# Programs of their own for the last two of 32 sequences in an attention and expert kernel

**Profiler page.** One profiled execution on the slowest core, in us unless ns is written; L12 is line 12 of the kernel. 1 busy time (PEld: TensorE's weight loads), 2 busy tenths in 40 slices (PEclk: granted clock), 3 DMA queues, 4 the chain that ended last, 5 costly groups with the idle time before them and its releaser, 6 DMA issues.

```text
span 506.9 us, 15266 instructions
## 1 busy us (share of the span) xinstructions
PE 470.8 (93%) x5250; PEld 367.4 (72%) x5250; DVE 424.0 (84%) x1111; ACT 396.4 (78%) x1062; POOL 347.1 (68%) x563
## 2 busy tenths in 40 slices
PE   2448799999999999999999999999999999999995
PEld 1326577787788787777878878778878888777753
DVE  4998669888989889888898988988889998888821
ACT  3655668888888888888888888888888888887773
POOL 7363737877777877777777777787777777755443
PEclk9999979999999999999999999999999999999998
DMA  4674745546556665654655666555556666651000
GB/s 124 170 168 97 192 128 133 143 125 166 139 133 152 157 161 135 160 143 114 160 149 136 155 162 157 146 140 149 139 127 155 147 153 157 150 135 32 14 14 22
DMA packets 64273, 67.66 MB, mean 133 GB/s; under 512 B 6828, under 2 KB 59180, under 8 KB 59484
## 3 DMA queue, kind: packets, MB, share of 16 engines
q1 hardware_dynamic: 64196, 66.68, 53.0%
HBM read 44.90 MB, written 21.23 MB: 130 GB/s over the span
## 4 chain that ended last, share of the span: by engine, by line
PE 84%; DMA 4%; DVE 3%; ACT 2%; issue 2%; SPq 2%; POOL 1%; POOLq 0%; DVEq 0%; ACTq 0%
PE m L852 21%; PE oT_ps L918 17%; PE scoreT_ps L895 12%; PE score_ps L877 11%; PE score_ps L872 5%; PE scoreT_ps L899 5%; PE m L960 3%; PE m L1003 3%; PE m L1021 3%; DMA qstack<-mT 2%; PE m L933 2%; PE m L1028 1%; DMA scratch<-parts 1%; PE m L969 1%; DVE qstack L720 1%
## 5 line engine op out<-in xcount | busy, mean ns | idle before, releaser
L636 DVE TENSOR_REDUCE negmax<-score_ps 128x2 f32<-128x512 f32 (+1 forms) x384 | 249.7, 677 | 40.9 <-PE score_ps L877 36.5
L510 ACT ACTIVATE probs<-scoreT_ps 128x512 f32<-128x512 f32 x384 | 216.9, 603 | 67.5 <-PE scoreT_ps L895 47.1
L406 POOL TENSOR_TENSOR fours<-lower,upper 128x512 f32<-128x512 f32 x64 | 81.7, 1277 | 51.7 <-ACT upper L560 51.5
L852 PE MATMUL m<-we_hl,xnT_hl 128*128 128x512 f32 x384 | 113.3, 417 | 0.0
L877 PE MATMUL score_ps<-kstack,qstack 123*128 123x256 bf16 x512 | 100.8, 279 | 5.8 <-DVE negmax L636 5.5
L895 PE MATMUL scoreT_ps<-qstack,kstack 123*128 123x256 bf16 x512 | 99.1, 276 | 5.3 <-DMA qstack<-mT 4.5
L918 PE MATMUL oT_ps<-probs,vaug 128*32 128x256 f32 (+1 forms) x2048 | 98.0, 332 | 0.2 <-ACT probs L510 0.2
L560 ACT ACTIVATE upper<-m,weight 128x128 f32<-128x128 f32 x256 | 73.1, 375 | 9.3 <-PE m L852 9.3
L918 PEld LDWEIGHTS oT_ps<-probs,vaug 128*32 128x32 f32 x2048 | 57.8, 110 | 30.1 <-issue 1.7
L852 PEld LDWEIGHTS m<-we_hl,xnT_hl 128*128 128x128 f32 x384 | 65.4, 191 | 9.1
L373 POOL TENSOR_TENSOR parts<-rest,parts 128x256 bf16<-128x256 f32 x60 | 40.1, 690 | 31.7 <-ACT parts L539 31.7
(11 more groups left out here) (83 smaller groups left out, 653.9 us busy)
## 6 DMA issues: line engine op xcount, KB each, us to landing
kstack<-scratch SPq DMA_DIRECT2D x93, 192.0 KB
scratch<-parts SPq DMA_DIRECT2D x64, 192.0 KB, 2.3
qstack<-scratch SPq DMA_DIRECT2D x62, 192.0 KB
qstack<-scratch SPq DMA_DIRECT2D x31, 256.0 KB
x_sb<-in_x SPq DMA_DIRECT2D x32, 128.0 KB, 2.3
scratch<-parts SPq DMA_DIRECT2D x32, 128.0 KB, 1.9
out<-out_sb SPq DMA_DIRECT2D x32, 128.0 KB, 3.3
qstack<-mT SPq DMA_DIRECT2D x64, 8.0 KB, 2.0
```

The costliest lines, as they stand in the source:

```text
L406: g.tensor_tensor(fours[:, :, q, :], lower[:, :, q, :], upper[:, :, q, :], ALU.add).then_inc(pool_sum, 1)
L510: a.activation(o, i, ACT.Exp, scale=SCALE).then_inc(act_exp, 1)
L636: v.tensor_reduce(o, score_ps[n % 2][:].rearrange("p (h k) -> p h k", h=w), axis=AX.X, op=ALU.max, negate=True).then_inc(dve_max, 1)
L852: ins = tn.matmul(o, l, r, start=first, stop=l is low)
```

**Starting point.**

- time, median of 3 runs: 509.58 us (509.15 to 509.74)
- profiled execution: its own time, and its span: 508.7 us, 506.9 us
- TensorE busy (matmul): 470.8 us, 93%
- VectorE, ScalarE, GpSimd busy: 424.0, 396.4, 347.1 us (84%, 78%, 68%)
- chain that ended last: TensorE 84%, DMA 4%, VectorE 3%, ScalarE 2%
- busy tenths of TensorE, last five of 40 slices: 9 9 9 9 5
- the same of VectorE: 8 8 8 2 1

**Reference program.**

```python
def attn(x, Wq, bq, Wk, bk, Wv, bv, Wo, bo):      # 16 heads of 8
    q, k, v = (heads(x @ W.T + b) for W, b in ((Wq, bq), (Wk, bk), (Wv, bv)))
    scores = jnp.einsum('bhqd,bhkd->bhqk', q, k) / math.sqrt(8)
    scores = jnp.where(causal, scores, -jnp.inf)
    attn = jax.nn.softmax(scores, axis=-1)
    out = jnp.einsum('bhqk,bhkd->bhqd', attn, v)
    return merge(out) @ Wo.T + bo

def ffn(x, gate_w, We):                           # top 2 of 8 experts
    top_val, top_idx = jax.lax.top_k(jnp.einsum('btd,ed->bte', x, gate_w), 2)
    top_w = jax.nn.softmax(top_val, axis=-1)
    y_all = jnp.einsum('btd,edm->btem', x, We)
    x_experts = jnp.take_along_axis(y_all, top_idx[..., None], axis=2)
    return jnp.sum(x_experts * top_w[..., None], axis=2)

xn = _layernorm(x)
x = x + attn(xn, ...) + ffn(xn, ...)
```

**Modification.** Over the loop's 32 slots, nothing changes. The last two slots are replaced by lists of their own on ScalarE, VectorE and TensorE; SyncE and GpSimd keep theirs with two changes. ONE is sequence 30, LAST is sequence 31. The maxima of LAST are transposed into m1 instead of m0, and VectorE alone splits them; the DMA of the first part is issued when the first part is ready, and the store of sequence 29 goes behind both. VectorE scales the upper experts of LAST and makes the copies oT and oTn of ONE and the first half of oT of LAST; ScalarE makes the second half and the oTn of LAST. TensorE transposes the first half of LAST's outputs before its last exponential item. Some products change places, among them those of the experts of LAST, which are one by one put between the scoreT items.

```diff
--- before.py
+++ after.py
@@ -228,6 +228,7 @@
         pe_moe, dve_lower, act_upper, pool_sum = sems("pe_moe", "dve_lower", "act_upper", "pool_sum")
         pe_o, dve_den, dve_o, pe_oTn, act_oTn, pe_y, dve_out = sems(
             "pe_o", "dve_den", "dve_o", "pe_oTn", "act_oTn", "pe_y", "dve_out")
+        dve_maxhigh, dve_upper, dve_oT, dve_oTn, pe_ofirst = sems("dve_maxhigh", "dve_upper", "dve_oT", "dve_oTn", "pe_ofirst")
         dve_passed, pe_passed, sp_passed, pool_passed = sems("dve_passed", "pe_passed", "sp_passed", "pool_passed")
 
         NSTACK = 6
@@ -236,9 +237,12 @@
         x_t = x.rearrange("(s q p) d -> s p q d", q=QT, p=P)
         out_t = out.rearrange("(s q p) d -> s p q d", q=QT, p=P)
 
-        def over_slots(slot):
-
-            for s in range(NSEQ + 2):
+
+        ONE, LAST = Seq(0, NSEQ - 2), Seq(0, NSEQ - 1)
+
+        def over_slots(slot, more=0):
+
+            for s in range(NSEQ + more):
                 slot(Seq(0, s), s)
 
         def has(s, k):
@@ -310,14 +314,19 @@
                                  rows[turned:turned + PART_ROWS, heads]).then_inc(sem, 16)
 
             def slot(t, s):
-                if has(s, -3):
+                if has(s, -3) and s != NSEQ:
                     store(t + (-3))
                 if has(s, -1):
                     m = t + (-1)
 
-                    sp.wait_ge(dve_mT, upto(m))
                     for part in range(MAX_PARTS):
+                        if s == NSEQ and part == 0:
+                            sp.wait_ge(dve_maxhigh, 1)
+                        else:
+                            sp.wait_ge(dve_mT, upto(m))
                         sp.dma_start(qstack[m.buf][MAX_ROW + part:MAX_ROW + part + 1], mT[:, part]).then_inc(dma_max, 16)
+                if s == NSEQ:
+                    store(t + (-3))
                 if s == 1:
                     load_stacks(Seq(0, PRE), slice(0, H), dma_stack[PRE])
                 if has(s, NB):
@@ -336,7 +345,7 @@
             store_parts(Seq(0, 1))
             load_stacks(Seq(0, 0), slice(H // 2, H), dma_stack[0])
             load_stacks(Seq(0, 1), slice(0, H), dma_stack[1])
-            over_slots(slot)
+            over_slots(slot, more=2)
             store(Seq(0, NSEQ - 1))
             sp.wait_ge(dma_out, upto(Seq(0, NSEQ - 1), unit=16))
 
@@ -402,7 +411,10 @@
             def sum_tile(m, q):
 
                 pool.wait_ge(dve_lower, upto(m, per=2, k=q + 1))
-                pool.wait_ge(act_upper, upto(m, per=2, k=q + 1))
+                if m.n == LAST.n:
+                    pool.wait_ge(dve_upper, q + 1)
+                else:
+                    pool.wait_ge(act_upper, upto(m, per=2, k=q + 1))
                 g.tensor_tensor(fours[:, :, q, :], lower[:, :, q, :], upper[:, :, q, :], ALU.add).then_inc(pool_sum, 1)
 
             def gates(t, k):
@@ -619,6 +631,15 @@
             act.wait_ge(pool_steps, MASK_SIGNALS)
             fill_keys(PRE)
             over_slots(slot)
+            for k in range(ITEMS - LAG, ITEMS):
+                take_exp(ONE, k)
+            for k in range(ITEMS):
+                take_exp(LAST, k)
+            act.wait_ge(pe_pv, upto(LAST, per=NG))
+            a.copy(oT[:, 1], oT_ps[:, S:2 * S]).then_inc(act_oT, 1)
+            act.wait_ge(pe_oTn, upto(LAST))
+            act.wait_ge(pe_y, upto(ONE))
+            a.copy(oTn[:], m0[:, 0:S]).then_inc(act_oTn, 1)
 
 
         @block.vector
@@ -726,6 +747,61 @@
                 for c in range(2):
                     v.scalar_tensor_tensor(rest[:, c, :], m2[:, c * S:(c + 1) * S], bqk_sb[:, c:c + 1],
                                            parts[:, c, 0, :], ALU.add, ALU.subtract).then_inc(dve_rest, 1)
+
+            def take_sums(fin):
+                dve.wait_ge(pe_o, upto(fin))
+                ins = v.reciprocal(rden[:].rearrange("p q (c j) -> p (q c) j", j=VGRP), outputs(HD, 1)[:, :, :, 0])
+                ins.then_inc(dve_den, 1)
+
+            def divide(fin):
+                dve.wait_ge(dve_den, upto(fin))
+                dve.wait_ge(pe_oTn, upto(fin + (-1)))
+                ins = v.tensor_tensor(o_sb[:].rearrange("p q (c j d) -> p (q c) j d", j=VGRP, d=HD), outputs(0, HD),
+                                      rden[:].rearrange("p q (c j) -> p (q c) j", j=VGRP).unsqueeze(3).to_broadcast(
+                                          [P, QT * H // VGRP, VGRP, HD]), ALU.mult)
+                ins.then_inc(dve_o, 1)
+
+            def add_result(fin):
+                dve.wait_ge(pe_y, upto(fin))
+                dve.wait_ge(pool_sum, upto(fin, per=RESULT))
+                dve.wait_ge(dma_out, upto(fin + (-1), unit=16))
+                v.tensor_tensor(out_sb[:].rearrange("p q d -> p (q d)"), m0[:, 0:S],
+                                res[:].rearrange("p q d -> p (q d)"), ALU.add).then_inc(dve_out, 1)
+
+            def last_upper(q):
+
+                dve.wait_ge(pe_moe, upto(LAST, per=4, k=2 * q + 2))
+                dve.wait_ge(pool_gate, upto(LAST, per=WEIGHT))
+                dve.wait_ge(pool_sum, upto(ONE, per=RESULT, k=q + 1))
+                v.tensor_tensor(upper[:, :, q, :], m2[:].rearrange("p (e m) -> p e m", e=EH),
+                                weight[LAST.buf][:, q, EH:E].unsqueeze(2).to_broadcast([P, EH, D]),
+                                ALU.mult).then_inc(dve_upper, 1)
+
+            def tail():
+                dve.wait_ge(pe_mT, upto(LAST))
+                dve.wait_ge(dma_max, upto(ONE, per=MAX_PARTS, unit=16))
+                v.tensor_copy(mT[:, 0], m1[0:H, 0:S]).then_inc(dve_maxhigh, 1)
+                dve.wait_ge(dve_maxhigh, 1)
+                v.tensor_tensor(mT[:, 1], m1[0:H, 0:S], mT[:, 0], ALU.subtract).then_inc(dve_mT, 1)
+                lower_experts(LAST, 0)
+                last_upper(0)
+                dve.wait_ge(pe_pv, upto(ONE, per=NG))
+                dve.wait_ge(pe_o, upto(ONE + (-1)))
+                v.tensor_copy(oT[:].rearrange("p r t -> p (r t)"), oT_ps[:]).then_inc(dve_oT, 1)
+                lower_experts(LAST, 1)
+                take_sums(ONE)
+                divide(ONE)
+                last_upper(1)
+                dve.wait_ge(pe_oTn, upto(ONE))
+                dve.wait_ge(pe_y, upto(ONE + (-1)))
+                v.tensor_copy(oTn[:], m0[:, 0:S]).then_inc(dve_oTn, 1)
+                add_result(ONE)
+                dve.wait_ge(pe_pv, upto(LAST, per=NG, k=VGRP))
+                dve.wait_ge(pe_o, upto(ONE))
+                v.tensor_copy(oT[:, 0], oT_ps[:, 0:S]).then_inc(dve_oT, 1)
+                take_sums(LAST)
+                divide(LAST)
+                add_result(LAST)
 
             def slot(t, s):
                 mix, fin = t + (-1), t + (-2)
@@ -762,27 +838,15 @@
                     if n == 6 and has(s, 0):
                         total(t)
                     if n == 8 and has(s, -2):
-                        dve.wait_ge(pe_o, upto(fin))
-                        ins = v.reciprocal(rden[:].rearrange("p q (c j) -> p (q c) j", j=VGRP), outputs(HD, 1)[:, :, :, 0])
-                        ins.then_inc(dve_den, 1)
+                        take_sums(fin)
                     if n == 9 and has(s, -2):
-
-                        dve.wait_ge(dve_den, upto(fin))
-                        dve.wait_ge(pe_oTn, upto(fin + (-1)))
-                        ins = v.tensor_tensor(o_sb[:].rearrange("p q (c j d) -> p (q c) j d", j=VGRP, d=HD), outputs(0, HD),
-                                              rden[:].rearrange("p q (c j) -> p (q c) j", j=VGRP).unsqueeze(3).to_broadcast(
-                                                  [P, QT * H // VGRP, VGRP, HD]), ALU.mult)
-                        ins.then_inc(dve_o, 1)
+                        divide(fin)
                     if n == 9 and has(s, -1):
                         lower_experts(mix, 1)
                     if n == 11 and has(s, NXT):
                         halve_input(t + NXT, s)
                     if n == 11 and has(s, -2):
-                        dve.wait_ge(pe_y, upto(fin))
-                        dve.wait_ge(pool_sum, upto(fin, per=RESULT))
-                        dve.wait_ge(dma_out, upto(fin + (-1), unit=16))
-                        v.tensor_tensor(out_sb[:].rearrange("p q d -> p (q d)"), m0[:, 0:S],
-                                        res[:].rearrange("p q d -> p (q d)"), ALU.add).then_inc(dve_out, 1)
+                        add_result(fin)
 
             def first_normalised(nxt):
                 dve.wait_ge(pool_rstd, upto(nxt))
@@ -839,6 +903,7 @@
             v.tensor_tensor(bias_out[:], bias_out[:], m0[:, 0:D], ALU.add).then_inc(dve_bias, 1)
 
             over_slots(slot)
+            tail()
 
 
         @block.tensor
@@ -900,13 +965,38 @@
                                         start=True, stop=True)
                 ins.then_inc(pe_scoreT, 1)
 
-            def values(f, grp):
+            def turn_maxima(m, bank):
+                for q in range(QT):
+                    ins = tn.transpose(bank[0:H, q * P:(q + 1) * P], negmax[m.buf][:, q], ident[:])
```

(99 more changed lines are left out.)

**Predicted.** TensorE was taken to bound the loop, but engine handovers, mostly through ScalarE, the last 24.5 us. 2.3 us (holding the maxima's 1.1) plus 0.5 at the end chain gave 2.8 us off: 506.8 us, range 505.4 to 508.2.

**Outcome.** The edit hardly moved the run time (-0.33%).

The kernel takes 0.9967 of the time before, 95% interval 0.9956 to 0.9977: about 1.7 us less, 1.2 to 2.2 (the medians, 507.53 and 509.02 us, differ by 1.5). The profiled execution took 507.89 us, span 506.1 us.

A forecast was written before the change was run, and what follows sets the result against it.

The forecast's parts named there:

- Maxima sooner: Last sequence's maxima: split by VectorE without waiting for the output addition, ready about 0.7 us sooner, landed near 486.5; about 1.1 us.
- ScalarE relieved, TensorE then limits: Last sequences: ScalarE loses some 3.5 us, TensorE then limits; last exponential ends near 496.6, 2.3 us sooner, first gain included.
- End chain: After the last exponential, 5.7 us: half the output copy and transposes come ahead, worth 0.5 us; final projection stays 1.24 us.
- All else stays: Work ahead of the end: the change acts only on the last 24.5 us, so the sum holds no term for the loop.
- The way to slower: VectorE's in-order copies hold TensorE between exponentials, some seven times half a microsecond: gain eaten, 510.3 us; slower at all 0.03.

**Why the time fell in the predicted range and the gain came out smaller.**

**Main cause.** The kernel is faster because the last two sequences end 2.25 us sooner after the loop (22.28 to 20.04 us from ScalarE's last scaling in the loop to the last addition with the last projection at full clock in both, 22.83 to 20.55 us at half clock in both). Half of it is the order of TensorE's products: with that order alone left of the change, the way to the last projection is 1.14 us shorter. The maxima's own bank, their split by VectorE and their transfers ahead of the store give 0.50, the scalings and copies taken off ScalarE 0.43, the early half of the last outputs 0.22 us, together 2.29 us where the whole way got 2.27 us shorter. The timed gain is smaller, 1.7 us (1.2 to 2.2). The change also leaves a doubled wait in the loop, and slots of the loop came late with it more often; that this is the missing 0.6 us is likely and not shown.

The prediction had 2.8 us off 509.58, so 506.8 us; measured were 507.53 us, inside its range of 505.4 to 508.2, and 1.7 us off a base that came out as 509.02 us in 22 executions. The range holds the time although the gain was 1.1 us smaller.

**Maxima sooner, 1.1 us.** The prediction had them ready 0.7 us sooner and landed 1.1 us sooner. (Its own landing times, 486.5 and 487.52 us, give 1.0.) Counted from the stretch's start they were ready 0.93 us sooner and landed 0.85 us sooner, at 5.28 instead of 6.13 us, but the first exponential that needs them starts only 0.65 us sooner: two groups of expert products are ahead of its scores in TensorE's order, and TensorE no longer waited for the transfer. With the old bank, the old split and the store ahead of the transfers put back, the stretch grew by 0.50 us. The step was right in kind and twice too large.

**ScalarE relieved, TensorE then limits; last exponential 2.3 us sooner.** It ended 1.84 us sooner (17.49 to 15.65 us). The prediction saw that TensorE would set the pace, yet named ScalarE's 3.5 us as what comes off. With the two scalings and the two copies put back on ScalarE (2.7 us of its busy time), the way to the last projection grew by 0.43 us only, since ScalarE waits 4.1 us for scores after the change and 1.8 us with the work back on it. The order of the products, which the prediction did not price, is the larger term (1.14 us); by the timelines it works by placing 1.44 us of value products where ScalarE has work queued, since ScalarE's wait of 1.16 us behind them is gone.

**End chain, 0.5 us; the projection stays at 1.24 us.** From the last exponential's end to the last addition it is 4.40 us instead of 4.83, at the same clock, 0.43 less and close to the 0.5. Net it is half: with the last outputs copied and transposed in one piece again the way to the projection grew by only 0.22 us, because the last exponential then ended 0.21 us sooner. The projection did not stay. The first pair of traces shows 0.94 us in this chain, and 0.5 of them are the clock: the granted clock fell from 2.4 to 1.2 GHz at 502.5 us before and at 505.1 after, so that one projection took 1.24 us and the other 0.73. The windows of the changed kernel with the wait single, where it fell at 502.5 too:

```profile
494.00:502.50 8.50, 6.66 (x93) 3.97 (x91) 2.56 (x6) 3.88 (x8) 4.01 (x4) 1.00 0.06 18
502.50:506.70 4.20, 1.22 (x4) 0.93 (x4) 0.42 (x1) 0.24 (x1) 0.00 (x0) 0.50 0.10 31
```

TensorE was busy 6.66 of 8.50 us before the fall. Whether the fall reaches the projection differs from one execution of the same kernel to the next, so no gain may be booked on it. The predicted sum of 2.8 us equals the 2.78 us of the first pair of traces only with this 0.5 in it, by luck.

**All else stays: the step that failed.** The sum took the loop as unchanged. The change calls a function that waits for the divided outputs behind a wait for the same thing, and so adds one semaphore instruction to each of 30 slots of TensorE. A slot (from one output addition to the next) stays 14.13 us long with it where nothing disturbs it. But TensorE's instructions are fetched in packets of 16,384 bytes, and each slot's extra instruction brings the later packets forward in their slots. Where one starts some 4 to 5.4 us into a slot, the second transfer of the maxima nearly always lands late (3.6 us after its issue instead of 1.9 in the pair of traces compared), and the slot is late by up to 1.35 us. In eleven traces 50 of the first 26 slots' 286 were late by over 0.1 us. All 50 had such a packet, and each was late by just what the landing was behind 6.45 us of its slot. In slots 3 and 22 the doubled wait moves a packet into this window and in slot 4 out of it. Over slots 1 to 24 the late ones add up to 2.6 us with it (mean of eight traces) and to 1.4 us without (mean of three), over slots 1 to 26 to 2.7 and 1.7. The kernel before with nothing but the wait doubled took 1.0021 of its time (1.0005 to 1.0036), 0.3 to 1.8 us more.

The Trainium skill, in Runtime: NRT & Kernel Launch, section Instruction fetch mechanics, says that instructions come in blocks of 16 KiB, 256 instructions each, and that the cost of crossing a block is mostly hidden. The trace agrees on the size (42 packets of 16,384 bytes for TensorE's 10,793 recorded instructions after the change). It agrees on the cost in the slots whose packet falls elsewhere, which keep their 14.13 us, and differs wherever the packet meets an urgent transfer. In DMA: Bandwidth & Descriptors, section Queues, rings and completion order, it says that a DMA engine alternates between its queues by whole packets. The landings fit that: in the 50 late slots the transfer landed 1.0 to 1.4 us behind the packet's end. The records do not tell which DMA engine carried what, so that it is this rule is not shown.

**What stays open.** How much of the missing 0.6 us (2.25 less 1.7) is the doubled wait and how much is chance is not settled by times: the changed kernel with the wait single took 0.9954 (0.9934 to 0.9975) of the time before, with it doubled 0.9967 (0.9956 to 0.9977), and the intervals overlap. Its one trace, with the wait single, also had 2.9 us of late slots up to slot 26 and began the end stretch at 483.50 us, no sooner than with it doubled (483.37). The times together point to the wait: in each of eight measurements with it doubled, the gain over before is 0.6 to 1.4 us less than the end stretch of that kernel gives at full clock; in the two with it single the difference is 0.4 us and none. These measurements share their runs of the kernel before, and their intervals are 1.1 to 2.8 us wide. The shift of the packets and what it does to single slots is shown; its mean cost has only the bound above.

**The way to slower.** The prediction's strongest way to slower, VectorE holding TensorE up in its strict order, did not come about: VectorE had 9.7 us of work in the last 24.4 us (4.2 us in the last 24.5 before), and the last exponential still ended 1.84 us sooner.

**What to carry to other kernels.**

At the end of a pipeline, price the order of the limiting engine's products before the relief of the engine next to it: here the order was worth 1.14 us and the relief 0.43. A block of products longer than the work that its neighbour has queued belongs where that queue is longer. Compare two programs' instruction counts for each engine before calling a part of them unchanged, and look for waits that a new helper repeats. Measure an end stretch from a common event, at equal clock, and the rest for itself; a gain of 2 us drowns in late slots otherwise.

**What the runs showed of the hardware.**

The fetches of TensorE's instructions take 0.6% of the DMA engines' time in sum, yet one of them (0.9 to 1.9 us) goes with a slot of 14.13 us that is late by up to 1.35 us, when it starts before two 8 KB transfers that TensorE waits for have landed. The end stretch repeated to 0.01 us between two executions of the changed kernel to the last projection, while the work ahead of it began that stretch anywhere from 481.4 to 485.7 us in the eleven traces.
